# Down product in 64-column tiles, slot rows on SyncE's queue, and an accumulating scatter in the second mixture

### What does this kernel compute?

```python
# first mixture: 64 experts, 6 a token, at most C = 384 slots an expert, F = 352
C = CAP_FACTOR * ((A + E - 1) // E)
...
g = jnp.einsum('ecd,efd->ecf', buf, w_gate)
u = jnp.einsum('ecd,efd->ecf', buf, w_up)
eo = jnp.einsum('ecf,edf->ecd', jax.nn.silu(g) * u, w_down)
gathered = eo[se, pos_c] * (sw * valid.astype(sw.dtype))[:, None]
y = jnp.zeros_like(x).at[st].add(gathered).reshape(B, S, D)
...
# second mixture: 8 experts, 2 a token, hidden size 512
act = (up + 1.0) * glu
expert_out = jnp.einsum('eti,eih->eth', act, down_proj) + down_proj_bias[:, None, :]
out = jnp.einsum('te,eth->th', scores, expert_out)
```

### What was edited?

In the first mixture an expert with at most 192 rows has its second token tile as two 64-column matmuls for each part of the contraction: the 64 rows stand as weights of either half of the array, each half against 256 of the 512 output columns, and write partitions 0 to 63 and 64 to 127 of the PSUM tile. The tile is scaled as 128x256 and scattered as 128 half rows. Slot rows are loaded by SyncE's queue, in four transfers an expert, after the weights of the expert before it; the rows of the halved tile are loaded twice. In the second mixture the gathers, the tiles `before` and the wait for them are gone; the scatter accumulates.

```diff
@@ experts
+HALF, DH = P // 2, D // 2
-WIDTHS = (CAP, 2 * P, 2 * P - 32, 2 * P - 64)
+WIDTHS = (CAP, 2 * P, 2 * P - 32, P + HALF)
...
             with eng.If(load > (CT - 1) * P):
-                body(CT)
+                body(CT, False)
             with eng.Else():
-                body(CT - 1)
+                with eng.If(load > P + HALF):
+                    body(CT - 1, False)
+                with eng.Else():
+                    body(CT - 1, True)
@@ sync
+            def load_rows(e, p):
+                def rows(at, n):
+                    return d["slots"][ds(e * CAP + at, n), :]
+                def body(n, halved):
+                    sp.dma_start(xs[p][0:HALF, 1, :], rows(P, HALF)).then_inc(xs_in[p], 16)
+                    sp.dma_start(xs[p][HALF:P, 1, :], rows(P if halved else P + HALF, HALF)).then_inc(xs_in[p], 16)
+                    if n == CT:
+                        sp.dma_start(xs[p][:, 0, :], rows(0, P)).then_inc(xs_in[p], 16)
+                        sp.dma_start(xs[p][:, 2, :], rows(2 * P, P)).then_inc(xs_in[p], 16)
+                    else:
+                        sp.dma_start(xs[p][0:HALF, 0, :], rows(0, HALF)).then_inc(xs_in[p], 16)
+                        sp.dma_start(xs[p][HALF:P, 0, :], rows(HALF, HALF)).then_inc(xs_in[p], 16)
+                by_load(sp, e, body)
+            def next_weights(e, p):
+                sp.wait_ge(out_done, CT * (e + 1))
+                load_weights(e, p)
+            def next_rows(e, p):
+                sp.wait_ge(tp_ready, CT * (e - 1))
+                sp.sem_inc(rows_used, 1)
+                sp.wait_ge(meta_ready, 4 * (e - 1))
+                sp.sem_inc(rows_used, 1)
+                load_rows(e, p)
...
+            with sp.Fori(1, E0 // 2 - 1) as j:
+                for p in range(2):
+                    next_weights(2 * j + p, p)
+                    next_rows(2 * j + p + 1, 1 - p)
@@ gpsimd
+                        if s == 1 and halved:
+                            pool.indirect_dma_start(out=half_rows, out_offset=bass.IndirectOffsetOnAxis(ap=back[p][:, s:s + 1], axis=0),
+                                                    in_=eo[p][:, s, 0:DH], in_offset=None, compute_op=ALU.add).then_inc(added, 16)
+                            continue
@@ scalar
-            def load_rows(e, p):
-                def body(n):
-                    act.dma_start(xs[p][:, 0:n, :], d["slots"][ds(e * CAP, n * P), :].rearrange("(s p) d -> p s d", p=P)).then_inc(xs_in[p], 16)
-                by_load(act, e, body)
...
@@ vector
+                    dve.tensor_tensor(back[p][:, 0:1], xs[p][:, 0:1, IDCOL], t.spare_row[:, 0:1], ALU.max).then_inc(meta_ready, 1)
+                    for k in range(2):
+                        at = slice(HALF * k, HALF * (k + 1))
+                        dve.tensor_tensor(back[p][at, 1:2], xs[p][at, 1:2, IDCOL + 1 + k], t.spare_row[at, CT:CT + 1], ALU.max).then_inc(meta_ready, 1)
...
+                        if s == 1 and halved:
+                            dve.tensor_scalar(eo[p][:, s, 0:DH], po[(CT * p + s) % 2][:, 0:DH], weight[p][:, s:s + 1], None, ALU.mult).then_inc(eo_ready, rest(n, s))
+                            continue
@@ tensor
+                            if s == 1 and halved:
+                                for c in range(2):
+                                    mm = pe.matmul(po[(CT * p + s) % 2][HALF * c:HALF * (c + 1), 0:DH], h[p][0:m, k, P:P + HALF],
+                                                   wd[p][0:m, k, DH * c:DH * (c + 1)], start=(k == 0), stop=(k == NF - 1))
+                                continue
@@ moe1
-                for s in range(JT):
-                    pool.indirect_dma_start(out=before[p][:, s, :], out_offset=None, in_=out_rows,
-                                            in_offset=bass.IndirectOffsetOnAxis(ap=token[p][:, s:s + 1], axis=0),
-                                            bounds_check=T - 1, oob_is_err=False).then_inc(before_in, 16)
...
-                                            in_=eo[p][:, s, :], in_offset=None, bounds_check=T - 1, oob_is_err=False).then_inc(stored, 16)
+                                            in_=eo[p][:, s, :], in_offset=None, bounds_check=T - 1, oob_is_err=False, compute_op=ALU.add).then_inc(stored, 16)
...
-                dve.wait_ge(before_in, 16 * JT * (job + 1))
...
-                    dve.scalar_tensor_tensor(out=eo[p][:, s, :], in0=po[(JT * p + s) % 2][:, :], scalar=weight[p][:, s:s + 1], in1=before[p][:, s, :],
-                                             op0=ALU.mult, op1=ALU.add).then_inc(eo_ready, rest(m, s))
+                    dve.tensor_scalar(eo[p][:, s, :], po[(JT * p + s) % 2][:, :], weight[p][:, s:s + 1], None, ALU.mult).then_inc(eo_ready, rest(m, s))
```

More of the change, by code:

```diff
@@ L707, in experts @@
         xs_in = [ph.sem(f"xs_in{p}") for p in range(2)]
-        adding, added, meta_ready = ph.sems("adding added meta_ready")
+        adding, added, meta_ready, rows_used = ph.sems("adding added meta_ready rows_used")
         tp_ready, xt_ready, gate_done, up_done, silu_ready, h_cleared, h_ready, out_done, eo_ready = ph.sems(
@@ L742, in _, with load_weights @@
         def _(sp):
-            with sp.Fori(0, E0 // 2) as j:
-                for p in range(2):
[L745 to L751, removed]
+            def load_weights(e, p):
+                sp.dma_start(wg[p][:, :, :], d["w_gate"][ds(e, 1), :, :, :].rearrange("o p c f -> (o p) c f")).then_inc(weights_in[p], 16)
+                sp.dma_start(wu[p][:, :, :], d["w_up"][ds(e, 1), :, :, :].rearrange("o p c f -> (o p) c f")).then_inc(weights_in[p], 16)
+                for k, (f, m) in enumerate(FT0):
+                    sp.dma_start(wd[p][0:m, k, :], d["w_down"][ds(e, 1), f:f + m, :].rearrange("o f d -> (o f) d")).then_inc(weights_in[p], 16)
@@ new lines, in next_weights @@
+            def next_weights(e, p):
[7 more added lines that the diff above has]
+                load_rows(e, p)
+            load_rows(0, 0)
+            load_weights(0, 0)
+            load_rows(1, 1)
+            load_weights(1, 1)
@@ L753, in _, with body @@
+            next_rows(2, 0)
+            with sp.Fori(1, E0 // 2 - 1) as j:
+                for p in range(2):
+                    next_weights(2 * j + p, p)
+                    next_rows(2 * j + p + 1, 1 - p)
+            next_weights(E0 - 2, 0)
+            next_rows(E0 - 1, 1)
+            next_weights(E0 - 1, 1)
         @block.gpsimd
         def _(pool):
+            half_rows = d["y"].rearrange("r (h c) -> (r h) c", h=2)
             def add_rows(e, p):
-                def body(n):
+                def body(n, halved):
@@ L758, in body @@
                     pool.wait_ge(eo_ready, 2 + CT * (e + 1))
-                    pool.wait_ge(meta_ready, 2 * (e + 1))
+                    pool.wait_ge(meta_ready, 4 * (e + 1))
                     pool.sem_inc(adding, 1)
                     for s in range(n):
+                        if s == 1 and halved:
+                            pool.indirect_dma_start(out=half_rows, out_offset=bass.IndirectOffsetOnAxis(ap=back[p][:, s:s + 1], axis=0),
+                                                    in_=eo[p][:, s, 0:DH], in_offset=None, compute_op=ALU.add).then_inc(added, 16)
+                            continue
@@ L800, in silus @@
                 by_width(act, e, body)
-            def load_rows(e, p):
-                def body(n):
-                    act.dma_start(xs[p][:, 0:n, :], d["slots"][ds(e * CAP, n * P), :].rearrange("(s p) d -> p s d", p=P)).then_inc(xs_in[p], 16)
-                by_load(act, e, body)
[L807 to L814, removed]
             copy_rows(0, 0)
-            reload(0, 0)
-            with act.Fori(0, E0 // 2 - 2) as j:
+            with act.Fori(0, E0 // 2 - 1) as j:
                 for p in range(2):
@@ L820, in _ @@
                     copy_rows(2 * j + p + 1, 1 - p)
[L821 to L826, removed]
             silus(E0 - 2, 0)
@@ L839, in take_meta, with body @@
             def take_meta(j, e, p):
-                def body(n):
-                    dve.wait_ge(xs_in[p], 16 * (j + 1))
+                def body(n, halved):
+                    dve.wait_ge(xs_in[p], 64 * (j + 1))
                     dve.tensor_copy(weight[p][:, 0:n], xs[p][:, 0:n, ds(e + WCOL, 1)].rearrange("p s o -> p (s o)")).then_inc(meta_ready, 1)
-                    dve.tensor_tensor(back[p][:, 0:n], xs[p][:, 0:n, IDCOL], t.spare_row[:, 0:n], ALU.max).then_inc(meta_ready, 1)
+                    if not halved:
+                        dve.tensor_tensor(back[p][:, 0:n], xs[p][:, 0:n, IDCOL], t.spare_row[:, 0:n], ALU.max).then_inc(meta_ready, 3)
+                        return
+                    dve.tensor_tensor(back[p][:, 0:1], xs[p][:, 0:1, IDCOL], t.spare_row[:, 0:1], ALU.max).then_inc(meta_ready, 1)
+                    for k in range(2):
+                        at = slice(HALF * k, HALF * (k + 1))
```

(35 more changed lines are left out.)

### Where does the old version spend its time?

The page is one execution under the profiler, slowest core; times in us unless marked ns, Lnnn a source line. Parts: engine busy times, 40 slices in busy tenths (PEclk is TensorE's granted clock), DMA queues, the critical chain, the costliest instruction groups (busy, mean ns, idle before and its releaser), DMA issues. The chain is left out here.

```text
span 2969.7 us, 52469 instructions
## 1 busy us (share of the span) xinstructions
PE 2705.7 (91%) x15206; PEld 1853.8 (62%) x15207; DVE 1281.7 (43%) x3890; ACT 1039.0 (35%) x3134; POOL 1172.7 (39%) x1639
## 2 busy tenths in 40 slices
PE   7899979999999999998599998999999865999997
PEld 3464437777777767776476676766766552555554
DVE  5641111121111111111377878878778743333433
ACT  1120001111111111111288877777788810112211
POOL 1125702222322323222366766757757514122222
PEclk9989999999999999999799999999999955999999
DMA  6597627777777777775815516426335008354552
GB/s 246 208 418 302 254 74 212 224 225 223 242 216 222 238 200 220 223 228 144 234 57 120 140 43 140 120 62 141 87 69 143 2 2 301 117 172 162 179 191 76
DMA packets 211789, 510.66 MB, mean 172 GB/s; under 512 B 29284, under 2 KB 72548, under 8 KB 201376
## 3 DMA queue, kind: packets, MB, share of 16 engines
q1 hardware_dynamic: 153744, 361.44, 38.1%
q0 software_dynamic: 38032, 89.79, 11.8%
q10 hardware_dynamic: 19840, 57.32, 5.6%
HBM read 330.76 MB, written 184.52 MB: 174 GB/s over the span
## 5 line engine op out<-in xcount | busy, mean ns | idle before, releaser
L1175 POOL TENSOR_SCALAR q_prob<-q_prob,q_norm 128x256 f32<-128x256 f32 x1024 | 493.5, 500 | 307.8 <-DVE q_norm L1409 307.8
L762 POOL DMA_INDIRECT rows_added<-e_eo,e_back x129 | 200.0, 1551 | 732.6 <-DVE e_eo L862 693.2
L920 PE MATMUL e_po<-e_wd,e_h 128*128 128x512 f32 (+1 forms) x774 | 343.5, 593 | 1.2 <-issue 0.7
L368 PE MATMUL q_tps<-g_ident,q_prob 128*128 128x128 f32 x2048 | 279.0, 279 | 59.3 <-POOL q_prob L1175 57.9
L905 PE MATMUL e_pg<-e_xt,e_wg 128*128 128x224 f32 (+6 forms) x1536 | 312.3, 346 | 4.8 <-DVE e_h L856 3.4
L799 ACT ACTIVATE e_sg<-e_pg 128x192 f32<-128x192 f32 (+6 forms) x192 | 66.2, 347 | 714.9 <-PE e_pg L905 526.2
L908 PE MATMUL e_pu<-e_xt,e_wu 128*128 128x224 f32 (+6 forms) x1536 | 310.3, 345 | 0.0
L368 PEld LDWEIGHTS q_tps<-g_ident,q_prob 128*128 128x128 f32 x2048 | 220.6, 141 | 125.9 <-POOL q_prob L1175 106.6
L905 PEld LDWEIGHTS e_pg<-e_xt,e_wg 128*128 128x128 f32 (+1 forms) x1536 | 268.0, 182 | 49.3 <-issue 33.7
L1300 ACT ACTIVATE q_prob<-q_masked,q_ntop 128x256 f32<-128x256 f32 x512 | 256.3, 502 | 107.1 <-DVE q_ntop L1407 106.1
L908 PEld LDWEIGHTS e_pu<-e_xt,e_wu 128*128 128x128 f32 (+1 forms) x1536 | 267.0, 182 | 14.0 <-issue 1.3
(11 more groups left out here) (250 smaller groups left out, 4053.5 us busy)
## 6 DMA issues: line engine op xcount, KB each, us to landing
e_wg<-in_w_gate SPq DMA_DIRECT2D x64, 704.0 KB, 4.3
e_wu<-in_w_up SPq DMA_DIRECT2D x64, 704.0 KB, 6.3
expert_slots<-z_zero SPq DMA_DIRECT2D x32, 1160.0 KB, 30.0
e_xs<-expert_slots ACTq DMA_DIRECT2D x63, 580.0 KB, 6.9
e_wd<-in_w_down SPq DMA_DIRECT2D x128, 256.0 KB, 8.1
q_ks<-split SPq DMA_DIRECT2D x128, 256.0 KB, 5.5
x_wgu<-in_gate_up SPq DMA_DIRECT2D x15, 2048.0 KB, 9.3
split<-q_high SPq DMA_DIRECT2D x80, 256.0 KB, 2.7
```

The lines of the kernel that those rows point to most:

```text
L368: mm = pe.transpose(psum[:, c * P:(c + 1) * P], src[:, c * P:(c + 1) * P], t.ident[:, :])
L762: pool.indirect_dma_start(out=d["y"], out_offset=bass.IndirectOffsetOnAxis(ap=back[p][:, s:s + 1], axis=0), in_=eo[p][:, s, :], in_offset= ...
L920: mm = pe.matmul(po[(CT * p + s) % 2][:, :], h[p][0:m, k, s * P:(s + 1) * P], wd[p][0:m, k, :], start=(k == 0), stop=(k == NF - 1))
L1175: pool.tensor_scalar(half, half, norm[(b * NU + u) % NN][:, k:k + 1], 1.0, ALU.mult, ALU.mult).then_inc(prob_ready, 1)
```

### What were the times without the change?

| | |
|---|---|
| median of 3 runs | 2966.88 us |
| profiled execution, its own time | 2971.41 us |
| its span | 2969.7 us |
| mean granted TensorE clock | 0.955 |
| TensorE busy (whole span) | 2705.7 us, 91% |
| VectorE, ScalarE, GpSimd busy | 1281.7, 1039.0, 1172.7 us |
| 446 to 1400 us (experts of the first mixture): TensorE busy | 948.84 of 954 us, clock 1.00 |
| the same stretch: DMA share, rate | 0.74, 218 GB/s |
| 2560 to 2970 us (jobs of the second mixture): TensorE busy | 371.87 of 410 us, clock 0.98 |

### What did the forecast say?

The prediction took TensorE to bound the first mixture's expert stage, with VectorE's scatter loop near its pace. It summed 2966.9 - 34 + 5 - 1 = 2937 us, range 2920 to 2959 us.

### What happened to the run time?

The kernel now needs 0.83% more time.

The changed kernel took 2993.53 us, the median of 4 runs (2991.6 to 2998.57), beside 2968.45 us (2965.48 to 2972.56) for the kernel before on the same chip: ratio 1.0083, 95% interval 1.0071 to 1.0095. It is slower by about 25 us; 2937 us, with a range of 2920 to 2959, was forecast.

What follows compares the result with a forecast made beforehand.

Steps and rivals of the forecast that it cites:

- The halved tile: First mixture, down product of 31 narrow experts: second token tile on two overlapping array halves saves 1.1 us each, 34 us.
- The loop of the scatter: First mixture: VectorE's loop of scaled tile, scatter, landing and metadata, 15.0 us a round, shortens but holds back 5 us.
- The second mixture's scatter: Second mixture: waits on gathers go (2.0 us before the up product), last scatter lands later; net about -1 us.
- The strongest way to the other side: Halves don't overlap or scatter loop holds 15 us per expert, extra transfers cost microseconds: 2973 us; slower by over 0.2%, 0.05.

### Why was the prediction wrong?

**Why a stall in VectorE costs TensorE so much.** VectorE stood 4.6 to 8.6 us at the top of the loop at each of the six jumps back, and 2.0 to 3.9 us behind the branch on the job's load that follows. Meanwhile TensorE filled its two PSUM buffers and stopped: its wait for VectorE ahead of the gate product rose from 3.9 to 35.3 us in all. The rest of the 40.5 us shows in the granted clock. The second mixture before (2459 to 2969 us), then after (2439 to 2989 us); the columns are the stretch, its length, busy us (and instructions) of TensorE, its weight load, VectorE, ScalarE and GpSimd, the granted clock, the DMA share and GB/s:

```profile
2459.00:2969.00 510.00, 447.69 (x1484) 257.46 (x1484) 188.40 (x402) 92.89 (x138) 123.54 (x124) 0.92 0.49 175
```

```profile
2439.00:2989.00 550.00, 457.61 (x1484) 264.44 (x1484) 185.56 (x400) 92.89 (x138) 100.95 (x78) 0.89 0.46 147
```

The kernel after, right behind a halt of 3.65 us that ended at 2649.38 us, and the work that followed (same columns):

```profile
2650.00:2653.20 3.20, 3.20 (x6) 1.67 (x6) 2.24 (x5) 0.52 (x1) 0.00 (x0) 0.50 0.52 194
2653.40:2687.00 33.60, 29.32 (x139) 19.05 (x137) 14.32 (x38) 9.50 (x15) 4.63 (x3) 1.00 0.34 99
```

TensorE did the same 1484 instructions in 457.6 instead of 447.7 us, at a mean granted clock of 0.89 instead of 0.92: after a halt part of its work ran at the lower level, 0.50, which is 1.2 GHz. 31.4 us of waits and 9.9 us of slower work are 41.3 us, against 40.5 measured.

**The halved tile** (forecast: 1.1 us saved for each of 31 experts, 34 us). The mechanism was right. Compared expert by expert, a narrow expert (at most 192 rows) whose down product is halved starts the next about 1.04 us earlier (12.79 instead of 13.83 us from gate product to gate product), because the two 64-column halves do overlap. When the expert ahead was halved too, or the next is not, 0.1 us is given back, since the first full-width weight load after the narrow ones isn't hidden any more. 31 times 0.93 us is 29 us, not 34. The Trainium skill, TensorEngine Tiling (Array Packing), section Key Properties, says that a change of tiling mode drains TensorE; the weight load that waited 0.76 us instead of 0.24 us agrees.

**The loop of the scatter** (forecast: scaled tile, scatter, landing and next metadata take 15.0 us a round, so near TensorE's pace that 5 us of the gain are held back). The size came near one wait by luck, and the reason failed. The 15.0 us between two scaled pairs were TensorE's own pace for an expert of 224 columns. In the kernel before, the gate products of just those experts start 15.11 us apart:

```profile
901.67 1.68 PE L905 MATMUL e_pg<-e_xt,e_wg 128*128 128x224 f32 x8
...
916.78 1.46 PE L905 MATMUL e_pg<-e_xt,e_wg 128*128 128x192 f32 x8
```

Narrow experts ran at 13.83 us in the same kernel. In the changed one they kept 12.8 to 12.9 us with few gaps, and outside one place TensorE waited 1.1 us in all for VectorE ahead of the gate product, so this loop did not set the pace there. It held TensorE back in one place, two experts after the only one of three tiles. TensorE's wait there, before and then after (1000 to 1250 us; total in us, how often, the longest):

```profile
PE e_pg L905 <- DVE e_h L856: 2.6, 1, 2.6
```

```profile
PE e_pg L942 <- DVE e_h L890: 7.8, 1, 7.8
```

That expert took 23.4 us instead of 18.2: VectorE stood 13.96 us ahead of its metadata (9.26 us before), until a third scatter, which GpSimd issued 8.8 us after the second, had landed. Why GpSimd issued it so late, in both kernels, was not tried. The second expert of the stage took 18.42 us instead of 16.39, with 1.67 us of wait ahead of its down product. Of the 29 us, 18.5 us were left at the last expert's gate product: of the 10.5 us lost, 6.1 went at the expert two behind the one of three tiles, 1.9 at the stage's second expert, and the rest in small gaps. The start of the second mixture came 20.4 us earlier in the changed kernel and 17.7 us earlier in the one with the 64 idle instructions. Part of that difference lies ahead of the experts: counted from the first expert's gate product it is 20.0 and 21.8 us, and 16.7 us with the first mixture's change alone. The move of the row loads to SyncE's queue was not run alone, so its part in this isn't separated.

**The second mixture's scatter** (forecast: the gathers' waits go, the last scatter lands later, net -1 us). This held in kind, with one row misread: the 2.0 us that were put to the gathers are TensorE's wait for VectorE's `x_up`, and of such waits, 3.9 us in all, 2.0 us stayed with the gathers gone. Alone the change took the stretch from 510.2 to 506.4 us, and the whole kernel to a ratio of 0.9992 (0.9982 to 1.0002). An accumulating scatter keeps GpSimd 1.54 us instead of 1.0 us and lands after 8.7 us in the median (the plain one after 7.5 us, in the kernel with the first mixture's change alone), but outside the end of the kernel TensorE did not wait longer for it.

**The strongest way to the other side** was named as halves that don't overlap, or the scatter loop at 15 us an expert, 2973 us. Neither happened. What did happen was outside the list, and with it taken away the kernel runs at 2949.8 us, inside the range of 2920 to 2959, and 13 us above the 2937 us forecast, mostly because the first mixture gave about 20 us and not 29.

### What carries over to other kernels?

Before the waits of a stage that the change should not have slowed are explained by its data, look for waits without a releaser at the top of a loop and behind its branches, or with a releaser that the program doesn't wait for there, and count the packets on the instruction queue in that stretch, before and after. If they rise, move the loop: idle instructions in a place where the engine waits anyway cost nothing here and gave back 44 us. And test a change with the loop in a good place, or the comparison is one of code positions: here the first mixture's change reads as 1.2% slower alone, and with the second mixture's change and a well-placed loop as 0.7% faster.

### What did the runs show of the hardware?

- VectorE's loop was refetched at every pass or not at all, by its position alone. A pass with refetching brought some 6 packets of 8 KB on queue 14, and VectorE stalls of 3.8 to 8.6 us at the jump back and up to 4.5 us behind the next branch. Which alignment is the good one was not measured over a range; two placements of each of two loops were run, and the shift of 64 instructions reversed both.
- Two 64-column tiles of the array, each with records of 256 columns, overlap fully enough that 12 records take 1.52 us. Going into this mode and out of it costs the hiding of one weight load on each side (it waits 0.76 and 0.39 us instead of 0.24); on the way out that is 0.1 us of TensorE's time.
- Accumulating instead of overwriting in a scatter of 128 rows of 2 KB costs GpSimd 0.54 us more an issue (1.54 against 1.0 us), and the landing has a median of 8.7 us, beside 7.5 us for the plain one.
